# Turning squares in place, one stretch per block for each product, and a new split of the last two blocks

### Which function is being tuned?

```python
u = par_u[0] * par_u[1] * (diag_u[:, None] * ego_u @ W_u) + ego_u
i = par_i[0] * par_i[1] * (diag_i[:, None] * ego_i @ W_i) + ego_i
e = jnp.concatenate([u, i], axis=0)
h = adj @ (adj.T @ e)
mu = jnp.mean(h, axis=-1, keepdims=True)
var = jnp.var(h, axis=-1, keepdims=True)
out = (h - mu) * jax.lax.rsqrt(var + LN_EPS) * ln_gamma + ln_beta + res
...
x = _layernorm(x + out, axis=-1)      # out is the value above, res is the input x
```

### Which lines change?

The squares are turned in their own places in `ring`, and `turned` is gone (scratch of the output stage moves into a half of `ring`). A turn waits until the first product has read the chunk's panels, and loads into a half of `ring` wait until the second product has used the chunk that lay there. The first product of a block from the fourth on is one stretch of ten loads between the two chunks of the block before; second chunk and first chunk of following blocks stand back to back, in two groups of PSUM banks used in turn. The last two blocks have chunks of 28 and 12 panels. The first chunk of the last block is added to `h_sums` by VectorE straight from PSUM. The output stage has batches of 12, 8 and 8 panels ahead of the end, and of 8 and 4 after it; the order of its steps on the other engines follows that.

```diff
-    PA = NT // 2
-    CUT = [PA] * (NB - 2) + [PA + SUP] * 2
-    PW = (PA + SUP) // 2 * Q
+    CUT = [20] * (NB - 2) + [28] * 2
+    PW = max(CUT) // 2 * Q
     GA = 2
-    SLOT = GA * PA * Q
     SA = [w // (GA * Q) for w in WIDTH]
     FIRST = [2 * sum(SA[:b]) for b in range(NB + 1)]
     HALF = [0] + [b % 2 for b in range(NB - 1)]
     AT = [0, 3 * W // 8] + [0] * (NB - 2)
     COLUMN = [sum(WIDTH[:b]) for b in range(NB)]
-    R = 4
     LAST, PREV = NB - 1, NB - 2
-    FREE = FIRST[PREV] + SA[PREV]
     LATE = [(PREV, 8, 13), (LAST, 0, 8), (PREV, 13, 16), (LAST, 8, 16)]
-    NORM = [(0, 12), (12, 12), (24, 8), (32, 8)]
+    HURRIED = (0, 1, 2, LAST)
+    NORM = [(0, 12), (12, 8), (20, 8), (28, 8), (36, 4)]
+    EARLY = 3
     NU = n_users // P
     UB = n_users // (P * SUP)
-    assert D == 64 and PA % SUP == 0 and NU % BATCH == 0 and R <= 2 * SA[0] and SA[PREV] == SA[LAST] == 8 and PREV % 2 != LAST % 2
...
         ring = sb("ring", [P, 2 * NT * W])
-        turned = sb("turned", [P, R * SLOT])
...
         def y_ps(b):
-            return bank[4] if b % 2 == 0 else bank[6]
+
+            return h_ps(b, 0)[3]
         def h_ps(b, chunk):
-            return bank[4:8] if b == LAST and chunk == 0 else bank[0:4]
+            return bank[4:8] if b % 2 == 0 and (b, chunk) != (LAST, 1) else bank[0:4]
...
             return (0, CUT[b]) if k < SA[b] else (CUT[b], NT - CUT[b])
         def slot(b, k):
-            size = GA * chunk_of(b, k)[1] * Q
-            if b < PREV:
-                at = number(b, k) % R * SLOT
...
-            return turned[:, at:at + size]
-
-        def first_panels(b):
-            return ring[:, HALF[b] * NT * W:(HALF[b] * NT + CUT[b]) * W]
+
+            t, n = chunk_of(b, k)
+            at = GA * Q * (k % SA[b])
+            return panels(b)[:, t:t + n, at:at + GA * Q]
...
             def pace(b, s, h):
                 i = 2 * s + h
-                if i == 1:
-                    sp.wait_ge(t_used, FIRST[b - 2] + 7)
-                elif 2 <= i <= 6:
-
-                    sp.wait_ge(a_used, NS * (b - 5) + i + 4)
-                elif 7 <= i <= 9:
-                    sp.wait_ge(t_used, FIRST[b - 2] + 2 * i - 5)
-                elif i == 11:
-                    sp.wait_ge(t_used, FIRST[b - 2] + 15)
-                elif 12 <= i <= 16:
-
-                    sp.wait_ge(a_used, NS * (b - 4) + i - 11)
-                elif i >= 17:
-
-                    sp.wait_ge(t_used, FIRST[b - 1] + (4 if b == LAST and i == 18 else 2 * i - 33))
+                if i <= 5:
+
+                    sp.wait_ge(a_used, NS * (b - 1) + i + 5)
+                elif i <= 10:
+                    sp.wait_ge(t_used, FIRST[b - 1] - SA[b - 2] + (2, 3, 5, 6, 8)[i - 6])
+                elif i <= 15:
+                    sp.wait_ge(t_used, FIRST[b - 1] + (2, 3, 5, 6, 8)[i - 11])
+                else:
+
+                    sp.wait_ge(a_used, NS * b + i - 15)
...
-                        sp.wait_ge(t_ready, FIRST[2])
-                    elif b > 3:
-
-                        sp.wait_ge(t_ready, FIRST[b - 2] + (SA[b - 2] if SUP * (s + 1) <= PA else 2 * SA[b - 2]))
+                    if b >= 3:
+
+                        sp.wait_ge(t_used, FIRST[b - 2] + (SA[b - 2] if SUP * s < CUT[b - 2] else 2 * SA[b - 2]))
...
-            for b in range(1, NB):
+            for b in range(1, LAST):
...
-            def copy_y(b, *halves):
+            def copy_y(b):
...
+                for c in range(2):
+
+                    for dh in range(1 if b in HURRIED else 2):
                         for g in range(4):
...
-            for b in range(2, NB):
+            for b in range(1, LAST):
                 move_sums(b, 0)
-                if b < LAST:
-                    copy_y(b + 1)
+                copy_y(b + 1)
                 if b < PREV:
                     move_sums(b, 1)
...
             add_e(4)
             def turn(b, k):
-                n = number(b, k)
-                at = GA * Q * (k % SA[b])
...
-                elif n >= R:
-                    dve.wait_ge(t_used, n - R + 1)
-                of = panels(b)[:, t:t + panels_n, at:at + GA * Q]
-                nc.vector.transpose(slot(b, k).rearrange("p (m t i) -> p t m i", i=Q, m=GA),
-                                    of.rearrange("p t (m j) -> p t m j", j=Q)).then_inc(t_ready, 1)
+
+                if k % SA[b] == 0:
+
+                    dve.wait_ge(a_used, NS * b + sum(chunk_of(b, k)) // SUP)
+                squares = slot(b, k).rearrange("p t (m j) -> p t m j", j=Q)
+                nc.vector.transpose(squares, squares).then_inc(t_ready, 1)
...
             def turn_y(b):
-                dve.wait_ge(y_done, b + 1)
...
-            y_after[FREE + 8] = LAST
-            y_after[FIRST[3]] = 3
+            def add_first():
+
+                dve.wait_ge(t_used, number(LAST, 7) + 1)
+                dve.wait_ge(h_added, moved(PREV, 0) + 4)
+                for g in range(4):
+                    to = sums_of(LAST, 0, g)
+                    nc.vector.tensor_tensor(to, sums_in(LAST, 0, g), to, ALU.add).then_inc(h_first, 1)
+
+
+            y_before = [3, 5, 7] + [6] * (PREV - 3) + [3] * 2
             for b in range(NB):
-                for k in range(2 * SA[b] if b < PREV else SA[b] if b == PREV else 0):
-                    if number(b, k) in y_after:
-                        turn_y(y_after[number(b, k)])
+                for k in range(2 * SA[b]):
+                    if k == y_before[b]:
+                        turn_y(b)
+                    if (b, k) == (LAST, 12):
+                        add_first()
                     turn(b, k)
-                    if (b, k) == (1, 3):
+                    if (b, k) == (0, 5):
                         make_tail()
                     if 3 <= b < 3 + NBATCH and k == 2 * SA[b] - 1:
                         mean_c(b - 3)
-            for b, k0, k1 in LATE:
...
-            for k in range(2, 4):
+            for k in range(EARLY, len(NORM)):
...
                 if b >= 2 and s == 0:
-
-                    pe.wait_ge(y_turned, b - 1)
+                    sums_left(b, 0, 3)
                 cols = WIDTH[b] // 2
                 for t in range(SUP * s, SUP * (s + 1)):
                     for c in range(2):
                         mm = pe.matmul(y_ps(b)[D * c:D * (c + 1), 0:cols], e_all[:, t * D:(t + 1) * D],
                                        panels(b)[:, t, cols * c:cols * (c + 1)], start=(t == 0), stop=(t == NT - 1))
-                    if b >= 4 and t == SUP * s:
-
-                        mm.then_inc(a_used, 1)
-                if s == NS - 1:
-                    mm.then_inc(y_done, 1)
+
+                mm.then_inc(a_used, 1)
...
             def sums_left(b, chunk, g):
-                if b == 0 and chunk == 1:
-                    pe.wait_ge(h_out, g + 1)
-                elif b == 1 and chunk == 0:
-                    pe.wait_ge(h_out, 4 + g + 1)
-                elif b == LAST:
-
-                    pass
-                elif b >= 1:
-                    pe.wait_ge(h_moved, 8 * (b - 1) + 4 * chunk - 4 + g + 1)
+                if chunk == 0 and b >= 2:
+                    gathered(b - 2, 1, g)
+                elif chunk == 1 and b < LAST:
+                    gathered(b, 0, g)
+
+            def gathered(b, chunk, g):
+                if b == 0:
+                    pe.wait_ge(h_out, 4 * chunk + g + 1)
+                else:
+                    pe.wait_ge(h_moved, moved(b, chunk) + g + 1)
...
             def multiply_slot(b, k):
-                n = number(b, k)
...
-                pe.wait_ge(t_ready, n + 1)
+                    if b in HURRIED:
+                        pe.wait_ge(y_ready_v, 2 * HURRIED.index(b) + 2)
+                pe.wait_ge(t_ready, FIRST[b] + k + 1)
                 cols = chunk_of(b, k)[1] // 2 * Q
-                by_half = slot(b, k).rearrange("p (m t h i) -> p m h t i", m=GA, h=2, i=Q)
+                by_half = slot(b, k).rearrange("p (t h) (m i) -> p m h t i", h=2, i=Q)
                 for i in range(GA):
                     m = i0 + i
...
                 if k == 0:
                     pe.wait_ge(tail_ready, 1)
-                    pe.wait_ge(h_added, moved(LAST, 0) + 4)
+                    pe.wait_ge(h_first, 4)
...
             behind(1, 0)
             product(0, 0, 3)
-            behind(1, 1, 2, 3)
+            behind(1, 1, 2, 3, 4)
             product(0, 3, 6)
-            behind(1, 4, 5, 6, 7, 8, 9)
+            behind(1, 5, 6, 7, 8, 9)
             behind(2, 0)
             product(1, 0, 5)
             behind(2, 1, 2, 3, 4, 5)
-            product(1, 5, 8)
+            product(1, 5, 7)
             behind(2, 6, 7, 8, 9)
-            product(1, 8, 10)
-            behind(3, 0, 1)
-            product(2, 0, 4)
-            behind(3, 2, 3)
-            product(2, 4, 8)
-            behind(3, 4, 5, 6)
-            product(2, 8, 12)
-            behind(3, 7, 8, 9)
-            product(2, 12, 16)
-            behind(4, 0, 1, 2, 3, 4)
```

(181 more changed lines are left out.)

### Where does the old version spend its time?

The page is one execution under the profiler, slowest core; times in us unless marked ns, Lnnn a source line. Parts: engine busy times, 40 slices in busy tenths (PEclk is TensorE's granted clock), DMA queues, the critical chain, the costliest instruction groups (busy, mean ns, idle before and its releaser), DMA issues.

```text
span 388.8 us, 15416 instructions
## 1 busy us (share of the span) xinstructions
PE 376.8 (97%) x7126; PEld 251.6 (65%) x7126; DVE 269.6 (69%) x276; ACT 104.1 (27%) x255; POOL 88.8 (23%) x100
## 2 busy tenths in 40 slices
PE   8989999999999999999999999999999999999991
PEld 7868766556666666666666666666666666566781
DVE  5997544665648494948557593948576584999976
ACT  2122210401250270143016102601520170025342
POOL 2300030303059311304030402213040304030432
PEclk9999999999999999999999999999999999999996
DMA  7999999999994989898898989898998999600004
GB/s 231 330 361 365 386 386 384 387 384 386 384 386 142 328 250 339 261 329 309 286 313 260 335 274 336 253 339 278 304 312 271 328 277 345 185 4 3 3 3 137
DMA packets 62582, 108.66 MB, mean 280 GB/s; under 512 B 3499, under 2 KB 16428, under 8 KB 62518
## 3 DMA queue, kind: packets, MB, share of 16 engines
q1 hardware_dynamic: 62208, 107.52, 81.8%
q10 hardware_dynamic: 310, 0.15, 0.2%
HBM read 106.35 MB, written 1.31 MB: 277 GB/s over the span
## 4 chain that ended last, share of the span: by engine, by line
PE 86%; SPq 7%; DMA 3%; DVE 2%; issue 0%; ACT 0%
PE psum L836 44%; PE psum L790 41%; SPq L354 6%; DMA ring<-in_adj_dram 3%; PE psum L854 1%; SPq L314 1%; PE psum L864 0%; DVE turned L691 0%; DVE x_all L697 0%; DVE x_all L710 0%; DVE h_sums L729 0%; SPq L301 0%; DVE y_rep L701 0%; ACT turned L509 0%; DVE y_rep L666 0%
## 5 line engine op out<-in xcount | busy, mean ns | idle before, releaser
L625 DVE STREAM_TRANSPOSE turned<-ring 128x1280 f32<-128x1280 f32 (+1 forms) x138 | 198.4, 1498 | 64.8 <-PE psum L836 64.1
L790 PE MATMUL psum<-ring,e_all 128*64 128x256 f32 (+2 forms) x1760 | 179.0, 361 | 1.0 <-DMA ring<-in_adj_dram 1.0
L790 PEld LDWEIGHTS psum<-ring,e_all 128*64 128x64 f32 x1760 | 118.9, 137 | 62.0 <-issue 11.4
L836 PE MATMUL psum<-turned,y_rep 32*64 32x320 f32 (+1 forms) x4416 | 157.9, 433 | 1.0 <-ACT y_rep L457 1.0
L836 PEld LDWEIGHTS psum<-turned,y_rep 32*64 32x64 f32 x4416 | 96.5, 132 | 57.7 <-issue 8.3
L402 POOL TENSOR_TENSOR h_sums<-h_new,h_sums 128x320 f32<-128x320 f32 (+1 forms) x72 | 61.4, 884 | 272.0 <-ACT h_new L470 272.0
L457 ACT COPY y_rep<-y_own 32x256 f32<-32x256 f32 (+2 forms) x152 | 59.5, 391 | 90.6 <-DVE y_own L635 88.8
L470 ACT COPY h_new<-psum 128x320 f32<-128x320 f32 (+1 forms) x72 | 29.3, 433 | 159.2 <-PE psum L836 139.9
L635 DVE STREAM_TRANSPOSE y_own<-psum 128x256 f32<-128x256 f32 (+2 forms) x11 | 4.6, 422 | 42.0 <-PE psum L790 42.0
L625 DVE STREAM_TRANSPOSE ring<-ring 128x1024 f32<-128x1024 f32 (+1 forms) x22 | 28.3, 1352 | 0.1
L836 PE MATMUL psum<-ring,y_rep 32*64 32x256 f32 (+1 forms) x704 | 22.5, 404 | 0.0
(11 more groups left out here) (57 smaller groups left out, 76.2 us busy)
## 6 DMA issues: line engine op xcount, KB each, us to landing
ring<-in_adj_dram SPq DMA_DIRECT2D x160, 512.0 KB, 5.4
ring<-in_adj_dram SPq DMA_DIRECT2D x10, 1024.0 KB, 14.2
ring<-in_adj_dram SPq DMA_DIRECT2D x10, 640.0 KB, 10.3
ring<-in_adj_dram SPq DMA_DIRECT2D x10, 384.0 KB, 7.2
x_all<-in_x_dram SPq DMA_DIRECT2D x5, 256.0 KB, 4.5
out_dram<-x_all SPq DMA_DIRECT2D x2, 384.0 KB, 3.3
out_dram<-x_all SPq DMA_DIRECT2D x2, 256.0 KB, 2.3
ring<-in_constants_dram ACTq DMA_DIRECT2D x1, 96.0 KB, 3.2
```

The source lines that it names most:

```text
L625: nc.vector.transpose(slot(b, k).rearrange("p (m t i) -> p t m i", i=Q, m=GA), of.rearrange("p t (m j) -> p t m j", j=Q)).then_inc(t_ready, 1)
L790: mm = pe.matmul(y_ps(b)[D * c:D * (c + 1), 0:cols], e_all[:, t * D:(t + 1) * D], panels(b)[:, t, cols * c:cols * (c + 1)], start=(t == 0) ...
L836: mm = pe.matmul(h_ps(b, chunk)[g][D * h:D * (h + 1), 0:cols], y_rep[b % 2][rows, m * D:(m + 1) * D], by_half[rows, i, h], start=(m == 0 a ...
```

### How fast was the old version?

| | |
|---|---|
| profiled execution, its own time | 390.56 us |
| span in the profile | 388.8 us |
| TensorE matmul (PE) busy | 376.8 us (97%), 7126 records |
| VectorE (DVE) busy | 269.6 us (69%) |
| ScalarE (ACT), GpSimd (POOL) busy | 104.1 us (27%), 88.8 us (23%) |
| mean granted TensorE clock | 0.992 of full |
| chain that ended last | PE 86%, DMA and its queue 10%, DVE 2% |
| last matmuls of the second product end | 376.7 us |
| costliest groups | turns of squares 198.4 + 28.3 us, first product 179.0, second product 157.9 + 22.5 |

### What happened to the run time?

Run time went up by 2.4%.

The changed kernel takes 398.6 us (median of five runs, 397.89 to 403.55) against 390.85 us before: a ratio of 1.0245, 95% interval 1.0168 to 1.0322. It is slower, since the whole interval lies above 1; two of its five runs lie at 403.4 and 403.6 us. The profiled run took 397.89 us, with a span of 396.1 us against 388.8. Its mean granted clock is 0.996 against 0.992 before, so the clock does not explain the difference.

What follows compares the result with a forecast made beforehand. It took TensorE's own stream, priced by columns and changes between products, as the bound from about 43 to 377 us: 391.07 - 3.3 + 0.3 + 2.0 - 0.3 = 389.8 us, 8 times in 10 between 387.4 and 392.3.

Steps and rivals of the forecast that it cites:

- TensorE is never idle, so only its own stream can save or cost time: From about 43 to 377 us TensorE is never idle, almost all in its two products; only its stream changes the time.
- Ten pairs of changes fewer, -3.3 us: Switches between TensorE's two products: 23 stretches of the second product become 13, at about 0.33 us a pair.
- In-place turns cost nothing in the middle: Middle blocks: squares turned in place wait for the first product's reads, but VectorE has time enough; no effect expected.
- The loads have slack: Middle blocks: the data loads have time to spare, so nothing was expected from them.
- A wait of about 2 us for the first sums of the last block: Last block: VectorE needs 25 us after load 7 for whole first sums, TensorE 23 us, so TensorE waits, +2.0 us.
- The end, -0.3 us: End of the kernel: a batch of 4 panels saves a few tenths, -0.3 us.
- The strongest way to a slower kernel, matmuls of 192 columns bound by weight loads: Rival: these matmuls take as long as those of 256, 16 slots at 0.86 instead of 0.65 us, +3.4, giving 393.2 us.
- the cut: Output stage: one more cut in the last product, +0.3 us.

### Why was the prediction wrong?

**The cause.** The change makes the kernel slower because TensorE runs out of instructions. Its program comes by DMA in packets of 256 instructions (56 packets, 0.92 MB). The second product uses one up in 4.3 us, the first in 14. With the data loads cut to 8 of 128 partitions a packet starts 0.33 us (median) after the piece before it begins. Under the full loads it waits longer, and TensorE can go on 2.2 to 2.6 us after it starts. A stretch of 16 slots holds three whole pieces in a row, and the median wait was 2.01 us (1.35 before), with 13 of 25 packets above the 1.9 us that can be hidden (3 of 22 before). So TensorE stood still at the borders of pieces, in the middle of slots, in eight stretches of the second product, 10.2 us in all of the profiled run. With matmuls twice as tall, half as many instructions and the same columns, loads and turns, the changed kernel took 387.6 us, and each long stretch 17.39 us. With the data loads cut the long stretches of the middle took 17.41 us, with all instructions in place. With the old order and loads in bursts the kernel before rose from 391.7 to 395.1 us.

The Trainium skill, "Runtime: NRT & Kernel Launch", section "Instruction fetch mechanics", says that instructions come in blocks of 16 KiB, 256 of them, by a DMA queue of the sequencer's own, the next while the current one is executed. The kernel's 56 packets of 16 KB agree. It also calls the cost of crossing a block "mostly hidden"; here crossings cost 10.2 us.

**TensorE is never idle, so only its own stream can save or cost time: the step that failed.** The premise was right and the conclusion too narrow. The stream was priced by columns and by changes, with no term for bringing the instructions themselves; that term measured 10.2 us. The kernel before showed three small signs, which the prediction passed over: 128 matmul records that took 5.07 us where others took 4.49, and two stretches of 9.14 and 8.98 us among many of 8.80 (start us, us, what):

```profile
75.58 5.07 PE psum L836 x128
187.51 9.14 PE psum L836 x256
275.76 8.98 PE psum L836 x256
```

They are the same stops: a packet in each of them waited 2.2 to 2.4 us.

**Ten pairs of changes fewer, -3.3 us: right.** With the taller matmuls, which take the stops away, the changed kernel needs 276.5 us from the end of the third block's first product to the end of the last block's, against 276.8 in the kernel before with the same tiles, though the new order and the split of the last two blocks put 2.8 us more work there (one slot of 1.08 and eight slots longer by 0.21): about 3.1 us saved. The Trainium skill, "TensorEngine Tiling (Array Packing)", section "Key Properties", says that a change of the tiling mode drains the engine. The price of 0.33 us for a pair of changes is in keeping with it.

**In-place turns cost nothing in the middle: right.** A turn of 20 panels takes 1.473 us against 1.478 before, and TensorE never waited more than 0.4 us for one.

**The loads have slack: wrong in what it left out.** TensorE's waits for data did not grow in the middle, but the loads are what instructions wait behind. Before, they ran faster during the first product: between 134 and 303 us the stretches of the first product saw 327 to 345 GB/s and those of the second 241 to 269. With the new marks the middle stretches of the second product see 289 to 304 GB/s.

**A wait of about 2 us for the first sums of the last block: too large.** It was 0.94 us. Turns of 28 and 12 panels took 2.01 and 0.94 us and the additions 0.60, as estimated, but from load 7 to whole sums took 24.0 us and not 25, and TensorE's side 23.2.

**The end, -0.3 us: right in sign.** From the last matmul of the second product to the end of the span it took 12.1 us before and 11.4 after.

**The strongest way to a slower kernel, matmuls of 192 columns bound by weight loads: did not happen.** The last 17 slots ahead of the output stage, nine of 12 panels and eight of 28, took 18.1 us where 17.8 and a change were due. The kernel became slower in a way that was not on the list.

The forecast was 1.3 us below the kernel before, and with the taller matmuls the changed kernel is 1.3 us below the kernel before with the same tiles (387.62 and 388.89). That the two agree is partly luck. The profiles of these two kernels give 3.1 us saved in the middle. They also give 1.0 us lost in the start, for which the forecast had nothing: one slot less is done before the third block's last load lands, and that load sets the time there. From the end of the last block's first product on, 1.2 us are lost (40.2 against 40.7 us, with 1.7 us less work), where the forecast had 2.0 us for the cut, the wait and the end together. The miss of the kernel's time is the missing term for the instructions. What stays open is how the loads should be spread so that long stretches are safe: eight in place of ten during a stretch brought nothing (400.1 us), and cutting the stretches to 12 and 4 slots with the marks left as they were made it 413.5 us.

### What carries over to other kernels?

Count the instructions as well as the columns: a packet of 256 instructions has to last longer than its own arrival under the load traffic of that moment, here about 1.9 us of wait and 2.4 us more. Small matmuls in short alternation with long ones hide it, and many in a row don't. When TensorE stops in the middle of a group in which nothing waits, and stops are multiples of 256 instructions apart (with the waits on semaphores counted), look at where the data loads fall, and make fewer and larger instructions before changing their order.

### What did the runs show of the hardware?

- With the data loads cut to some 20 GB/s, a packet of instructions starts 0.33 us (median) after TensorE begins the piece before; with the full loads, 240 to 390 GB/s on the same engines, the median is 1.35 to 2.42 us.
- Tiles of 64 x 64 stream the same columns as tiles of 32 x 64 in the same time (17.39 us for 16 slots against 17.41 without stops) with half the instructions (36 packets in place of 56).
- Matmuls of 192 columns on 32 x 64 tiles ran at their proportion of the columns: 160 records took 3.51 us and 64 took 1.56, by the difference a pair of matmul and weight load every 20 ns.
- Twice, in the middle of a kernel, the granted clock fell to 0.50 (1.2 GHz) for 3.41 us right after TensorE had stood idle: after 3.0 us of waiting for a load, and after a stop of 2.76 us for instructions. At that level 16 matmuls of the first product took 3.43 us in place of 1.95.
- The changed kernel's time differs more from run to run, 397.9 to 403.6 us, than with half the instructions, 387.3 to 387.9 us, or than that of the kernel before, 389.7 to 392.6 us over all its runs. Only the fastest of the five was profiled, so which stops grow in the others is not shown.
